# New orders of work, PSUM banks and filler matmuls in a fused cross-attention and product-key expert kernel

## What was changed

The computation is the same. The order of the calls on TensorE, ScalarE, GpSimd and VectorE is new, as are nearly all PSUM banks and the order in which VectorE adds heads (`SUMMED`). The fillers of `KEEP_WARM` go from 22 to 33 and mostly to other places. On GpSimd `outer(3, 7)` moves from behind `add_more(3, 5)` to before `merge(2, 2)`; `block_k(1)` and `block_v(1)` of VectorE move behind the first softmax shifts. The diff, without the table of banks and the middle of the long lists:

```diff
--- before.py
+++ after.py
-SUMMED = [[2, 3, 1, 0], [3, 0, 2, 1], [2, 1, 0], [3, 0, 2, 1]]
+SUMMED = [[2, 1, 3, 0], [0, 3, 2, 1], [2, 1, 0], [1, 2, 0, 3]]
...
-    ('attn', 3): 1, ('heads', 2, 1): 1, ('heads', 3, 0): 1, ('hidden', 2, 1): 1, ('kv', 0): 2, ('kv', 1): 1,
-    ('norm', 2): 1, ('pairs', 0, 4): 1, ('pairs', 1, 0): 1, ('pairs', 1, 2): 1, ('pairs', 2, 4): 1, ('proj', 1): 1,
-    ('proj', 3): 1, ('q', 0): 2, ('scores', 1, 0): 1, ('simsT', 2, 1): 1, ('y', 0): 2,
+    ('attn', 2): 1, ('attnT', 3): 1, ('heads', 3, 1): 2, ('kept', 0, 0): 1, ('kept', 1, 0): 1, ('kept', 3, 0): 1,
+    ('kv', 0): 2, ('pairs', 1, 0): 1, ('pairs', 1, 5): 2, ('pairs', 2, 1): 2, ('pairs', 2, 2): 1,
+    ('pairs', 2, 3): 1, ('pairs', 2, 4): 1, ('pairs', 3, 3): 1, ('q', 1): 1, ('scores', 1, 0): 4, ('sims', 3): 2,
+    ('simsT', 0, 0): 1, ('simsT', 1, 1): 1, ('y', 0): 3, ('y', 1): 2, ('y', 3): 1,
...
-            warm_up(); project_kv(1); project_kv(0); turn_y(0); project_q(0); turn_y(1); score(0); turn_y(2)
-            project_q(1); score(1); turn_scores(0, 0); project_q(2); turn_scores(0, 1); fold_keys(0); attend(0, 0)
-            attend(0, 1); turn_scores(1, 0); turn_heads(0, 0); turn_heads(0, 1); turn_scores(1, 1); score(2)
-            turn_y(3); turn_attn(0); fold_keys(1); project_out(0); attend(1, 0); project_q(3); attend(1, 1)
...
-            turn_sims(3, 0); pair(2, 0); gather(0, 1, 4); gather(0, 0, 4); pair(3, 4); mix(0, 1); lower(2, 0)
-            lower(3, 5); mix(0, 0); lower(3, 4); pair(3, 3); pair(3, 2); gather(1, 1, 4); gather(1, 0, 4); pair(3, 0)
-            lower(3, 3); lower(3, 2); mix(1, 0); lower(3, 0); pair(3, 1); mix(1, 1); gather(3, 1, 4)
-            gather(2, 0, TOTAL); lower(3, 1); gather(2, 1, TOTAL); gather(2, 0, 4); gather(2, 1, 4); gather(3, 0, 4)
-            gather(3, 0, 7); gather(3, 1, 7); mix(2, 1); gather(3, 0, TOTAL); gather(3, 1, TOTAL); mix(2, 0)
-            mix(3, 0); mix(3, 1)
+            warm_up(); project_kv(0); turn_y(0); turn_y(1); project_q(0); project_q(1); score(0); turn_y(2)
+            turn_y(3); score(1); turn_scores(0, 0); project_q(2); turn_scores(0, 1); project_kv(1); attend(0, 0)
+            turn_scores(1, 0); attend(0, 1); turn_heads(0, 0); fold_keys(0); turn_heads(0, 1); turn_scores(1, 1)
+            score(2); turn_attn(0); fold_keys(1); project_out(0); project_q(3); attend(1, 1); turn_fold()
...
+            lower(1, 3); lower(2, 5); pair(1, 2); pair(2, 4); pair(2, 2); lower(1, 2); pair(2, 1); lower(2, 4)
+            pair(1, 1); lower(2, 2); lower(2, 1); pair(2, 3); turn_sims(3, 1); lower(1, 1); gather(0, 0, 4)
+            pair(2, 0); lower(2, 3); gather(0, 1, 4); turn_sims(3, 0); mix(0, 0); pair(3, 5); lower(2, 0); mix(0, 1)
+            pair(3, 4); hidden(3, 1); lower(3, 5); gather(1, 1, 4); lower(3, 4); gather(1, 0, 4); pair(3, 1)
+            pair(3, 2); mix(1, 1); mix(1, 0); lower(3, 1); pair(3, 0); lower(3, 2); gather(2, 0, TOTAL); pair(3, 3)
+            lower(3, 0); gather(2, 1, TOTAL); gather(3, 0, 4); lower(3, 3); gather(3, 1, 4); gather(2, 0, 4)
+            gather(2, 1, 4); gather(3, 1, 7); gather(3, 0, 7); gather(3, 0, TOTAL); gather(3, 1, TOTAL); mix(2, 0)
+            mix(2, 1); mix(3, 0); mix(3, 1)
...
-            gelu(1, 1); find_below(1, 3); find_below(1, 0); find_below(2, 5); find_below(1, 2); find_below(2, 2)
-            keep(2, 5); find_below(2, 4); find_below(1, 1); keep(2, 4); find_below(2, 3); find_below(2, 1)
-            keep(2, 3); gelu(3, 1); copy_simsT(3, 0); find_below(2, 0); find_below(3, 5); find_below(3, 4)
-            keep(3, 5); keep(3, 4); find_below(3, 3); find_below(3, 2); find_below(3, 0); find_below(3, 1)
...
+            find_below(0, 0); find_below(1, 6); gelu(1, 1); find_below(1, 0); keep(1, 6); gelu(0, 1)
+            find_below(1, 3); find_below(2, 5); gelu(3, 0); keep(2, 5); find_below(1, 2); find_below(2, 4)
+            find_below(2, 2); find_below(2, 1); keep(2, 4); find_below(1, 1); find_below(2, 3); copy_simsT(3, 1)
+            find_below(2, 0); copy_simsT(3, 0); keep(2, 3); find_below(3, 5); find_below(3, 4); keep(3, 5)
+            gelu(3, 1); find_below(3, 1); keep(3, 4); find_below(3, 2); find_below(3, 0); find_below(3, 3)
...
-            set_up(); root_in(0); add_bias(0); add_bias(3); set_up_bias(); root_in(1); round_spread(); add_bias(1)
-            add_bias(2); root_attended(0); shift_raw(2, 1); shift_raw(2, 0); shift_raw(3, 1); shift_raw(3, 0)
-            split(0); root_attended(1); pair_few(0, 1); pair_cands(0, 1); pair_cands(0, 0); pair_few(0, 0)
-            root_attended(2); split(1); pair_few(1, 1); outer(0, 7); pair_few(1, 0); pair_cands(1, 1); pair_few(2, 1)
-            pair_cands(2, 1); merge(0, 0); resume(0, 7); root_attended(3); pair_cands(1, 0); outer(1, 7)
-            pair_few(2, 0); merge(0, 1); split(2); split(3); pair_cands(2, 0); resume(1, 7); merge(1, 0); outer(2, 6)
-            pair_few(3, 0); pair_few(3, 1); merge(0, 2); merge(1, 1); pair_cands(3, 1); merge(2, 0); pair_cands(3, 0)
-            merge(1, 2); outer(2, 7); merge(2, 1); outer(3, 6); resume(2, 7); resume(2, 6); merge(2, 2)
-            add_more(3, 5); outer(3, 7); resume(3, 7); resume(3, 6)
+            root_in(0); set_up(); set_up_bias(); root_in(1); add_bias(1); add_bias(2); add_bias(0); add_bias(3)
+            round_spread(); root_attended(0); shift_raw(2, 1); shift_raw(2, 0); shift_raw(3, 0); shift_raw(3, 1)
+            split(0); pair_few(0, 1); root_attended(1); pair_cands(0, 1); pair_few(0, 0); pair_cands(0, 0); split(1)
+            root_attended(2); pair_few(1, 1); pair_cands(1, 1); outer(0, 7); pair_cands(1, 0); pair_few(1, 0)
+            split(2); pair_few(2, 0); merge(0, 0); root_attended(3); outer(1, 7); pair_cands(2, 1); pair_few(2, 1)
+            merge(1, 0); merge(0, 1); split(3); pair_cands(2, 0); merge(1, 1); outer(2, 6); merge(0, 2)
+            pair_few(3, 1); pair_cands(3, 1); resume(0, 7); pair_few(3, 0); merge(2, 0); outer(2, 7); merge(1, 2)
+            pair_cands(3, 0); outer(3, 6); merge(2, 1); resume(2, 6); outer(3, 7); merge(2, 2); add_more(3, 5)
+            resume(2, 7); resume(3, 7); resume(1, 7); resume(3, 6)
...
-            norm_in(0); block_k(1); scale_in(1); scale_in(0); block_k(0); norm_in(1); block_v(1); block_v(0)
-            scale_in(2); find_peak(0, 0); find_peak(0, 1); shift_scores(0, 0); shift_scores(0, 1); find_peak(1, 0)
-            find_peak(1, 1); shift_scores(1, 0); shift_scores(1, 1); scale_in(3); divide(0); find_peak(2, 1)
...
-            add_kept(0, 1); find_first(2, 0); sort(3, 0); mask(1, 7); sort(3, 1); add_kept(0, 0); find_rest(2, 0)
-            add_kept(1, 3); add_kept(1, 0); find_first(3, 1); mask(2, 6); add_kept(1, 2); add_kept(2, 2)
-            add_kept(1, 1); find_rest(3, 1); find_first(3, 0); add_kept(2, 1); gate(0, 1); gate(0, 0)
-            find_rest(3, 0); add_kept(2, 0); finish(0); mask(2, 7); mask(3, 6); gate(1, 0); add_kept(3, 3)
-            gate(1, 1); add_kept(3, 0); finish(1); add_kept(3, 2); mask(3, 7); gate(2, 1); add_kept(3, 1); gate(2, 0)
-            gate(3, 0); gate(3, 1); finish(2); finish(3)
+            norm_in(0); scale_in(0); scale_in(1); norm_in(1); block_k(0); block_v(0); scale_in(3); scale_in(2)
+            find_peak(0, 0); find_peak(0, 1); shift_scores(0, 0); shift_scores(0, 1); find_peak(1, 0)
+            shift_scores(1, 0); find_peak(1, 1); block_k(1); shift_scores(1, 1); divide(0); find_peak(2, 0)
+            find_peak(2, 1); norm_attended(0); block_v(1); scale_attended(0); find_peak(3, 0); find_peak(3, 1)
...
+            mask(1, 7); add_kept(0, 3); sort(3, 0); find_first(2, 1); add_kept(0, 0); find_rest(2, 1); add_kept(1, 0)
+            sort(3, 1); find_rest(2, 0); add_kept(1, 3); find_first(3, 1); add_kept(1, 2); mask(2, 6); add_kept(2, 2)
+            add_kept(2, 1); add_kept(1, 1); gate(0, 0); gate(0, 1); find_rest(3, 1); find_first(3, 0); add_kept(2, 0)
+            find_rest(3, 0); gate(1, 1); finish(0); gate(1, 0); mask(2, 7); mask(3, 6); add_kept(3, 1)
+            add_kept(3, 2); add_kept(3, 0); mask(3, 7); add_kept(3, 3); finish(1); gate(2, 0); gate(2, 1); gate(3, 1)
+            gate(3, 0); finish(2); finish(3)
```

More of the change, by code:

```diff
@@ L91 @@
 PLACES = {
[L92 to L106, removed]
+    ('attn', 0): 6, ('attn', 1): 2, ('attn', 2): 5, ('attn', 3): 4, ('attnT', 0): 6, ('attnT', 1): 0,
@@ new lines @@
+    ('attnT', 2): 7, ('attnT', 3): 1, ('fold',): 5, ('heads', 0, 0): 4, ('heads', 0, 1): 1, ('heads', 1, 0): 5,
+    ('heads', 1, 1): 2, ('heads', 2, 0): 5, ('heads', 2, 1): 1, ('heads', 3, 0): 2, ('heads', 3, 1): 6,
+    ('hidden', 0, 0): 7, ('hidden', 0, 1): 4, ('hidden', 1, 0): 1, ('hidden', 1, 1): 4, ('hidden', 2, 0): 7,
+    ('hidden', 2, 1): 4, ('hidden', 3, 0): 4, ('hidden', 3, 1): 0, ('kept', 0, 0): 7, ('kept', 0, 1): 6,
+    ('kept', 1, 0): 3, ('kept', 1, 1): 2, ('kept', 2, 0): 3, ('kept', 2, 1): 0, ('kept', 3, 0): 1,
@@ new lines @@
```

(76 more changed lines are left out.)

## What the kernel has to compute

```python
x = x + xattn(layernorm(x), ctx, ctx, W_Q, b_Q, W_K, b_K, W_V, b_V, W_O, b_O)   # 16 heads, softmax over 64
h = layernorm(x)
x_norm = h * rsqrt(mean(h * h) + EPS) * norm_w
q = (x_norm @ wq).reshape(B, T, 8, 2, 128)
sim = einsum('bthpd,hkpd->pbthk', q, keys)
s1, i1 = top_k(sim[0], 16)
s2, i2 = top_k(sim[1], 16)
all_scores = s1[..., :, None] + s2[..., None, :]
final_scores, pk = top_k(all_scores.reshape(B, T, 8, 256), 16)
final_idx = take_along_axis(all_idx, pk)
hidden = gelu(einsum('btd,bthkd->bthk', x_norm, expert_down[final_idx])) * relu(final_scores)
x = x + einsum('bthk,bthkd->btd', hidden, expert_up[final_idx])
```

## Baseline

| What | Before |
|---|---|
| median of 3 runs | 94.36 us (92.09 to 95.19) |
| profiled execution, its own time | 92.87 us |
| its span, slowest core (4) | 90.9 us |
| spans of the eight cores | 89.0 to 90.9 us |
| busy TensorE / weight load | 81.9 / 55.0 us |
| busy VectorE / ScalarE / GpSimd | 73.8 / 64.8 / 60.1 us |

### Its profile

The page is one execution under the profiler, slowest core; times in us unless marked ns, Lnnn a source line. Parts: engine busy times, 40 slices in busy tenths (PEclk is TensorE's granted clock), DMA queues, the critical chain, the costliest instruction groups (busy, mean ns, idle before and its releaser), DMA issues.

```text
span 90.9 us, 1958 instructions; the slowest of 8 cores (89.0 to 90.9 us)
## 1 busy us (share of the span) xinstructions
PE 81.9 (90%) x569; PEld 55.0 (60%) x569; DVE 73.8 (81%) x306; ACT 64.8 (71%) x109; POOL 60.1 (66%) x124
## 2 busy tenths in 40 slices
PE   4998599999998999997989999979999998779990
PEld 1463387665575537874538675324767775679990
DVE  1276996557495999999999999998999999949931
ACT  2313235796989999999999999999999897400000
POOL 2138008038899999999999999997599912990000
PEclk9999957999999999999999999999999999999999
DMA  0989998000000000000470931949999980740011
GB/s 18 271 190 261 299 269 308 7 0 0 0 4 7 4 4 0 0 0 0 90 151 0 173 58 31 200 87 202 173 202 173 193 159 5 144 87 0 0 37 50
DMA packets 3577, 8.76 MB, mean 96 GB/s; under 512 B 368, under 2 KB 1776, under 8 KB 3440
## 3 DMA queue, kind: packets, MB, share of 16 engines
q0 software_dynamic: 1296, 4.72, 27.5%
q1 hardware_dynamic: 1856, 3.61, 14.1%
q10 hardware_dynamic: 416, 0.33, 1.1%
HBM read 3.67 MB, written 0.26 MB: 43 GB/s over the span
## 4 chain that ended last, share of the span: by engine, by line
POOL 36%; PE 22%; issue 14%; DVE 13%; DMA 10%; ACT 3%; POOLq 0%; ACTq 0%
DMA probsT<-kept 7%; POOL probsT L818 6%; PE psum L525 5%; POOL few L764 5%; POOL cands L764 4%; PE psum L538 4%; DMA for_kv<-in_for_kv 3%; PE psum L417 3%; POOL cands L783 3%; DVE sorted L946 3%; POOL probsT L829 3%; POOL next_best L781 3%; POOL sims_hl L755 3%; PE psum L404 2%; POOL cands L789 2%
## 5 line engine op out<-in xcount | busy, mean ns | idle before, releaser
L682 ACT ACTIVATE below<-psum,cut 128x1024 bf16<-128x1024 f32 x26 | 28.4, 1176 | 1.5 <-PE psum L496 1.5
L496 PE MATMUL psum<-spread,simsT 128*128 128x512 f32 x52 | 18.9, 458 | 1.3 <-ACT kept L687 0.6
L1006 DVE SCALAR_TENSOR_TENSOR scores<-psum,scores 128x1024 f32<-128x1024 f32 x15 | 18.3, 1219 | 0.6 <-PE psum L506 0.5
L506 PE MATMUL psum<-below,below_ident 128*128 128x512 bf16 x52 | 15.1, 382 | 1.2 <-ACT below L682 0.8
L496 PEld LDWEIGHTS psum<-spread,simsT 128*128 128x128 f32 x52 | 8.7, 189 | 5.6 <-ACT kept L687 1.5
L486 PEld LDWEIGHTS psum<-xnT,downT 128*128 128x128 f32 x64 | 8.1, 191 | 1.8 <-ACT geluT L676 1.0
L486 PE MATMUL psum<-xnT,downT 128*128 128x128 f32 x64 | 8.7, 279 | 0.1
L796 POOL TENSOR_TENSOR scores<-sims 128x1024 f32<-128x1024 f32 x4 | 8.5, 2115 | 0.0
L538 PEld LDWEIGHTS psum<-up,geluT 128*128 128x128 f32 x64 | 7.8, 191 | 0.8 <-DVE geluT L1014 0.6
L538 PE MATMUL psum<-up,geluT 128*128 128x128 f32 x64 | 8.2, 276 | 0.0
L818 POOL DMA_DIRECT2D probsT<-kept x5 | 4.6, 927 | 5.0 <-DMA probsT<-kept 3.5
(11 more groups left out here) (105 smaller groups left out, 184.2 us busy)
## 6 DMA issues: line engine op xcount, KB each, us to landing
probsT<-kept POOLq DMA_DIRECT2D x5, 512.0 KB, 4.6
wqT<-in_wqT SPq DMA_DIRECT2D x1, 1024.0 KB, 9.2
probsT<-wqT POOLq DMA_DIRECT2D x2, 512.0 KB, 4.7
probsT<-scores POOLq DMA_DIRECT2D x2, 512.0 KB, 4.9
spread_f<-in_spread SPq DMA_DIRECT2D x1, 512.0 KB, 10.7
downT<-in_downT SPq DMA_DIRECT2D x1, 512.0 KB, 11.5
up<-in_up SPq DMA_DIRECT2D x1, 512.0 KB, 12.4
keysT<-in_keysT SPq DMA_DIRECT2D x1, 256.0 KB, 6.7
```

The source lines that it names most:

```text
L496: mm = pe.matmul(ps[:, s * BANK:(s + 1) * BANK], simsT[:, t, h, :], spread[:, s * BANK:(s + 1) * BANK], start=True, stop=False, skip_group ...
L506: mm = pe.matmul(bank(b + s), below_ident[:], below[:, b // 2, s * BANK:(s + 1) * BANK], start=False, stop=True, skip_group_check=True)
L682: nc.scalar.activation(below[:, p.bank // 2, :], p.ps[:], ACT.Relu, scale=-1.0, bias=cut[:, t, h:h + 1]).then_inc(below_ready[p.bank // 2], 1)
L1006: ins = nc.vector.scalar_tensor_tensor(total, p.ps[:], 0.0, total, ALU.max, ALU.add)
```

## Measured

The edit cost 0.87% of the run time.

| | Before | Changed |
|---|---|---|
| median (20 runs each) | 92.95 us (92.0 to 95.19) | 93.33 us (92.9 to 95.03) |
| ratio to the kernel before | 1 | 1.0087, 95% interval 1.0056 to 1.0119 |
| profiled execution, its own time | 92.87 us | 92.9 us |
| spans of its eight cores | 89.0 to 90.9 us | 90.4 to 91.0 us |
| span of a core at full clock, median | 89.9 us | 90.9 us |

The changed kernel is 0.9% slower, a small difference, but its interval leaves out 1. The ratio leaves out executions in which one die ran disturbed or that lay over 1.5% above the fastest of their kernel, so it isn't the quotient of the two medians. With 20 runs the kernel before stands at 92.95 us, not at the 94.36 us of the first three.

A forecast was written before the change was run, and what follows sets the result against it. It took the chain of accumulating DMAs into tile 2 to set the tail, behind a full stretch from 56 to 76 us. Savings of 0.9, 0.4 and 0.4 us sum to 1.7; 94.36 less 1.7 gives 92.6 us, range 89.8 to 95.4.

The forecast's parts named there:

- 0.9 us less work behind: Tail on TensorE: two gathers of TOTAL of tile 2 go ahead of those needing tile 3's addition; 0.9 us saved.
- Their work stays as it is: From 56 to 76 us, ScalarE, VectorE and TensorE keep their work, so gains come only before or after.
- The new order does not shorten the DMA chain.: Tail: the serial accumulating DMAs into head 4 of tile 2 stay as long; no gain counted from them.
- so that the last mask comes earlier: Tail: one outer product (2.12 us) moves into the wait for the second DMA landing; off the path, no gain counted.
- VectorE has slack there: Tail: VectorE has spare time around the last mask, so bringing that mask earlier is off the path.
- The start, 0.4 us: Start: half of block_v's four instructions, 0.86 us on the chain, move behind the first scores; 0.4 us saved.
- One small copy fewer ahead of keep(2, 4), 0.4 us: ScalarE: about one small copy fewer stands ahead of keep(2, 4), which starts the DMA chain; 0.4 us saved.
- The fillers: TensorE: eleven more fillers at 394 ns, 4.3 us in all; most should fall into waits.
- The rival in the prediction: Half the fillers delay ScalarE's pairs, two gates delay the third DMA a microsecond: 96.5 us; slower by over 2%: 0.20.

## Afterwards

### Why the prediction was wrong

The forecast was 1.7 us faster; the kernel is 0.9% slower. The time of 92.6 us (92.66 by its own sum) lies near the measured 93.33 us only because it was reckoned from 94.36 us, and more runs put the kernel before at 92.95 us. The direction was wrong, and that the time lay in the range is luck.

**The main cause.** The new TensorE list puts two calls of `pair`, one of `lower` and three fillers behind the gathers of tile 1 that stood elsewhere or nowhere before, and those gathers can start no earlier than at about 72.5 us, when an accumulating DMA of tile 1 has landed. From there to the last `finish` the kernel before takes 15.57 us and the changed one 16.26 us. TensorE is busy 13.80 of 15.56 us of that stretch before (core 0), and 15.90 of 16.25 us after. Work that leaves the part ahead of a point should let it come sooner. Put into the kernel before, this list made the stretch 16.59 us long but let it begin 0.6 us earlier, so that a core whose TensorE had its full clock became 0.4 us longer. In the changed kernel, where such a core is 1.0 us longer (90.9 us against 89.9), this gain is missing: the DMA lands later than before, by about 0.6 us, and TensorE waits 0.23 to 1.07 us for it on seven of eight cores, where before it waited on none. With that wait alone taken away, in a kernel that leaves heads out of tile 1's sum, such a core took 90.2 us, 0.7 us less.

VectorE has little room in the same stretch: on core 0 it works almost without a pause from 73.1 to 86.2 us. Two of its masks that ran ahead of the gates of tile 1 now stand behind them and behind the landing, and the first three sums of tile 3, which began at 74.92, 76.75 and 78.31 us before, follow in a row from 77.42 us on. Without the three fillers alone the stretch was 16.05 us and the kernel no faster; with 1.1 us taken from TensorE and two other tails rearranged it was 16.42 us, no shorter than with those two alone (16.46); with a third order of VectorE's list and one `lower` moved ahead of a mix, so that VectorE's first sum of tile 3 began at 76.33 us and not near 77.7, it was 15.79 us and a core at full clock took 90.3 us. That both engines are needed is inferred from these runs; no run took time from VectorE alone. The 0.3 to 0.4 us that remain between the kernel before and either of these kernels (the landing wait removed, three tails reordered) are not assigned.

**The step that failed: "0.9 us less work behind" the addition of tile 3.** The two gathers did move ahead of it. But the step took the addition for the thing on which the tail hangs, and in the new order it isn't: TensorE waited 1.0 us for it before, and not at all after:

```profile
79.07 0.63 PE L525 MATMUL psum<-for_q,probsT 128*128 128x128 f32 x4 [1.01 <-POOL probsT L829]
```

I counted what left the stretch behind the old release point and didn't count what the same lists put behind the next one. A sum of TensorE's calls from the first gather of tile 1 to the end, before and after, could be had from the two lists and the rows: about 2.0 us more, against two waits of 1.35 us together that the trace showed (this one and one of 0.34 us).

**"Their work stays as it is"** between 56 and 76 us. The amount of TensorE's work in that stretch hardly changed, 18.70 us and 18.43 us, but which work it is did: two calls of `pair` left it towards the end of the kernel, and the forecast gave them no term.

**"The new order does not shorten the DMA chain."** It made it later. The second DMA of tile 2 was issued at 71.89 us in place of 69.04 (core 0). Between the first and the second GpSimd now has two outer products in place of one, 1.9 us more, and the rest is the later first DMA and short waits. It had less company and landed after 4.5 us in place of 6.0, so the addition began 0.9 us later, at 77.22 us on average against 76.33. That cost nothing by itself: the run with the landing wait removed left these DMAs where they were and was 1.1% faster than the changed kernel beside it.

**The outer product moved "so that the last mask comes earlier".** The wait of 1.31 us that VectorE had ahead of that mask is gone, but the mask came later, at 81.22 us against 80.83 on core 0, because the masks and sums ahead of it had. That "VectorE has slack there" held for the kernel before and no longer for the changed one.

**The start, 0.4 us.** Little of this came, and none of it lasted. On core 0 VectorE began the first maximum of the softmax at 9.59 us against 9.82, ScalarE the first exponential at 12.57 us against 12.63, and the first `find_below` at 30.92 us against 30.75. What held the later ones was not looked into. The row of 0.86 us for `block_v` was of core 4, the one core of that execution whose clock fell soon afterwards.

**One small copy fewer ahead of keep(2, 4), 0.4 us.** This didn't come either. The DMA that keep(2, 4) releases went out at 63.85 us against 63.62 on core 0; ScalarE, never idle in the 14 us up to 70 us before, was busy 12.57 of them.

**The fillers.** There were 20 before and not 22, as the counts x20 and x33 of the pages and the tables of the two kernels say, so thirteen were added and not "eleven": 5.1 us and not 4.3 at 394 ns each. They are 397 ns long each by the rows, but 0.22 us each where they stand back to back on the chain. The three in the tail are 0.65 us of it; without them it shortened by 0.2 us. So two thirds of them did fall into waits, as forecast. What the forecast put at nothing is what fillers and order gave back: a TensorE clock that fell less often. In the executions that the ratios count, 22 of 240 core spans had a lowered clock before and 1 of 216 after. It goes with the lists ahead of the tail: with the kernel before and only its tail changed it was 10 of 64, and with the changed kernel and only its tail changed (the fillers out, the tails reordered, the landing wait removed) 3 of 392 in all; two kernels with masks held up, in one of which the trace shows the fall in the tail itself, are left out. No run tells the fillers of that part from its new order.

**The rival in the prediction** (two gates ahead of mask(2, 7) hold the third DMA back) did occur: on core 3 GpSimd waited 2.69 us with that mask named as the last to come. It wasn't what set the end, and its 96.5 us were far off.

### What to carry to other kernels

When a new order takes away the wait that ended last, look for the next release point and add up, for each engine, all that the new lists put behind it; the tail is as long as the fullest of them, and work that a wait used to hide is now paid in full. Work moved from ahead of a release point to behind it is free only if the point itself can come sooner, and a DMA that lands at its own time holds it back. Two full engines that feed each other must be relieved together, or little is won. Before a ratio of some tenths of a per cent is believed, compare the spans of cores at full clock: here one variant had a ratio of 0.9996 and cores that took 1.3 us longer. And an order that lets two engines work on SBUF at the same time has to be checked for pairs that exclude each other: in a kernel that came out 3.9% slower, one mask moved ahead by two microseconds met a GpSimd operation on every core, and the tail was 1.4 to 1.6 us longer where only that mask was held up and 3.1 to 3.5 us where the next one was too.
